# One Silu on ScalarE in place of tanh and a VectorE product, in the scan stage of a three-stage kernel

## The chip, the cores and the metric

One core of a Trainium2 chip runs the whole kernel. The metric is the device time of one execution in microseconds. Three executions of the kernel before took 2125.57, 2129.16 and 2130.06 us.

## What is computed

The model is one block over 32 sequences of 64 tokens, width 512: a cross attention, a selective scan (Mamba) and a feed-forward stage, each with its residual. The change lies in the scan. Cut to what matters:

```python
xz = einsum('bld,ed->ble', xn, in_proj_w)          # 2 x 1024 channels
x_inner, z = split(xz, 2)
xc = silu(causal_conv(x_inner, conv_w, 4 taps) + conv_b)   # this is u
dt, B, C = softplus(...), ..., ...                  # from x_proj(xc)
h = exp(dt * A) * h + (dt * u) * B                  # 16 states per channel
y = sum(h * C) + D_param * u
out = einsum('ble,de->bld', y * silu(z), out_proj_w) + residual
```

silu(v) is v times sigmoid(v), which is also v/2 times (tanh(v/2) + 1).

## The kernel before, in words

The scan stage is the function mamba. It goes over 8 groups (NG) of 256 tokens (TG, four sequences). The 1024 channels lie as 8 chunks (EC) of 128 partitions; in the preparation they are handled as four pairs of chunks (NP, PAIR). A group is 32 slots; slot s scans 4 states (NQ) of chunk s // 4. Each engine has its own instruction stream, written out by hand in `group`: in every slot it does its part of the scan, and then, by the lists of slots XSLOT, ZSLOT and so on, a piece of the preparation of the next group (`prepare`). The streams meet only at semaphores, and every engine works in order. The first group is prepared ahead of the loop; groups 1 to 7 are prepared while the group before is scanned.

One slot of the scan: ScalarE writes exp(dt*A) into one of two banks of psA (`decays`, line 1134 the zeros at the starts of the sequences, line 1138 four Exps), two slots ahead; GpSimd writes dt*u*B into a ring of eight tiles hs (`drive`, L947); VectorE scans (L1037), and multiplies with C (`read_out`, L1045), or, in the slots of POOLED (s % 8 in 1, 4, 6), GpSimd does that (L964); TensorE adds the states of a chunk in psY (L1304) with the matrix half_ident, the identity times one half, behind u times D (L1294, diag_skip). `gate` (L1052) multiplies psY with zs. The bank of psA comes free with the scan in a POOLED slot and with the product with C in the others.

The preparation of the x half of a pair: PE projects into psP (L1326, slots 3, 7, 11, 15 in XSLOT), ScalarE pads and applies the last tap (`pad`, L1167 and L1170), VectorE adds three taps (`convolve`, L1016, two slots later), ScalarE takes the tanh (`tanh_x`, L1176), and VectorE makes u (`finish_u`, L1023, another slot later). All taps and the bias are halved at the start (L993), so that psP holds half of the argument of silu, and u = (tanh + 1) * psP. The z half: PE projects (slots 19, 23, 26, 29 in ZSLOT), ScalarE takes tanh(z/2) (`tanh_z`, L1182), and VectorE makes zs = (tanh + 1) * z two slots later (`finish_z`, L1007). That is twice silu(z); the matrix half_ident and diag_skip, made on GpSimd (L262 to L265), take the half back. Between the two halves come `rows_out` (L1218), and in slots 21 to 31 the softplus of the next group: `soften` (Abs L1192, Exp L1195, Ln L1197, once per half of the channels), `rectify` (L1212, Relu) and `softplus` on VectorE (L1029). The next group's norm (L1148) and the copies of its turned input (L1161) lie in slots 0 to 2. psP is one bank, which the pairs of x, the pairs of z and one rectified pair use in turn: PE waits for u_made or zs_made before it writes the next.

Of the kernel before, what the change touches and what calls it, by code (L numbers as in the profile page):

```python
# [12 lines left out]
P = 128  # L13
# [71 lines left out]
def xattn(nc, io, c, xres, statsout, w):  # L85
# [6 lines left out]
    with ExitStack() as ctx:  # L92
# [119 lines left out]
        @block.gpsimd  # L212
        def _(pool):
            def split_ctx(u, p):

                if not (type(u) is int and u < 2):
                    pool.wait_ge(qblk_made, u - 1)
                pool.wait_ge(ctx_in[p], (u - p) * 8 + 16)
                pool.sem_inc(pool_turns, 1)
                pool.tensor_copy(ctx_hi[p].bitcast(F32R), ctx_raw[p]).then_inc(ctx_hi_made, 1)  # L220
                pool.wait_ge(ctx_hi_made, u + 1)
                pool.tensor_tensor(ctx_lo[p].bitcast(F32R), ctx_raw[p], ctx_hi[p], ALU.subtract).then_inc(ctx_split, 1)

            split_ctx(0, 0)
            for p in range(2):
                pool.memset(qblk[p][:], 0.0).then_inc(prefilled, 1)
                pool.memset(val[p][:, :, :, DH:DH + 1], 1.0).then_inc(prefilled, 1)
            split_ctx(1, 1)
            pool.wait_ge(veps_made, 1)
            pool.tensor_tensor(rstd[:, 0:4], veps[:, 0:4], c["mhalf"][:, 0:4], ALU.pow).then_inc(rstd_made, 1)  # L230
            pool.wait_ge(prefilled, 4)

            def spread_q(u, p, second):

                pool.wait_ge(ctx_split, min(u + 2, U) if type(u) is int else u + 2)
                pool.wait_ge(qT_made, u + 1)
                if second:
                    pool.wait_ge(s_done, BLK * (u - 1))
                pool.sem_inc(pool_turns, 1)
                for j in range(4):  # L240
                    r = slice(DH * j, DH * j + DH)
                    ins = pool.tensor_copy(qblk[p][r, :, :, j, :], qT[r, :, :].rearrange("p c (b t) -> p c b t", b=BU))  # L242
                ins.then_inc(qblk_made, 1)

            spread_q(0, 0, False)
            pool.wait_ge(qblk_made, 1)
            pool.wait_ge(veps_made, 2)
            pool.tensor_tensor(rstd[:, 4:U], veps[:, 4:U], c["mhalf"][:, 4:U], ALU.pow).then_inc(rstd_made, 1)
            split_ctx(2, 0)
            spread_q(1, 1, False)  # L250
            with pool.Fori(1, U // 2 - 1) as i:
                for p in range(2):
                    split_ctx(2 * i + p + 1, 1 - p)
                    spread_q(2 * i + p, p, True)
            split_ctx(U - 1, 1)
            spread_q(U - 2, 0, True)
            spread_q(U - 1, 1, True)

            mamba_powers(pool, c, w, range(0, KNOWN), 0)
            pool.wait_ge(w["in"], 64)  # L260
            skip = w["vec"][:, DC + EC * (KC + 3):DC + EC * (KC + 4)]
            pool.tensor_scalar(w["half"][:], c["ident"][:], 0.5, None, ALU.mult).then_inc(w["tables_made"], 1)  # L262
            pool.wait_ge(w["tables_made"], 1)
            for k in range(EC):
                ins = pool.tensor_scalar(w["diag"][:, k, :], w["half"][:], skip[:, k:k + 1], None, ALU.mult)  # L265
            ins.then_inc(w["tables_made"], 1)
        @block.vector
        def _(dve):
# [469 lines left out]
def mamba_tensors(nc, ctx, win_at, win):  # L738

    def sb(name, shape, dt=F32):  # L740
        return ctx.enter_context(nc.sbuf_tensor(name, shape, dt))

    w = {
        "win_at": win_at, "win": win, "wout": sb("woutT", [P, EC, D]), "xproj": sb("xprojT", [P, EC, 2 * NS + 1]),
        "decay": sb("decay", [P, EC, NS]), "vec": sb("vec", [P, DC + EC * (KC + 4)]),
        "mv": sb("mv_mamba", [P, U, 2]), "small": sb("ln_small", [P, 6, U]),
        "half": sb("half_ident", [P, P]), "diag": sb("diag_skip", [P, EC, P]),
    }
    for name in ("in", "win_in", "win_scaled", "tables_made", "sums_made", "powers_made"):
        w[name] = ctx.enter_context(nc.semaphore("mamba_" + name))  # L750
    return w
# [62 lines left out]
def mamba(nc, io, c, xres, statsin, statsout, w, w1_in):  # L814

    with ExitStack() as ctx:
# [3 lines left out]
        def sem(name):  # L820
# [10 lines left out]
        xnT = sb("xnT", [P, DC, TG])  # L831
        xpad = sb("xpad", [P, PAIR, BG, L + KC - 1])
        log1p = sb("log1p", [P, EARLY, TG])[:]
        thx, thz = sb("thx", [P, PAIR, TG]), sb("thz", [P, PAIR, TG])
        half, diag = w["half"], w["diag"]
        uT = [sb(f"uT{p}", [P, EC, TG]) for p in range(2)]
        zs = [sb(f"zs{p}", [P, EC, TG]) for p in range(2)]
        dtT, duT = sb("dtT", [P, EC, TG]), sb("duT", [P, EC, TG])
# [15 lines left out]
        yr_made, y_turned, xnT_made = sem("yr_made"), sem("y_turned"), sem("xnT_made")  # L854
        xt_done, zt_done, xp_done, ns_done, out_done = (sem(n) for n in (
            "xt_done", "zt_done", "xp_done", "ns_done", "out2_done"))
        xpad_made, xth_made, zth_made, xss_made, soft_made, dA_made = (sem(n) for n in (
            "xpad_made", "xth_made", "zth_made", "xss_made", "soft_made", "dA_made"))
        conv_made, u_made, zs_made, dt_made, scan_made, hc_made, gate_made, out_read, xres_made = (sem(n) for n in (
            "conv_made", "u_made", "zs_made", "dt_made", "scan_made", "hc_made", "gate_made", "out2_read", "xres_made"))  # L860
        du_made, dbu_made = sem("du_made"), sem("dbu_made")
# [127 lines left out]
        def _(dve):  # L989
# [9 lines left out]
                mamba_norm(dve, link, w, statsin, range(KNOWN, U), 1 + n)  # L999
            dve.sem_inc(ready, 1)  # L1000

            def finish_z(g, j, p, first):

                dve.wait_ge(zth_made, NP * g + j + 1)
                if not first:
                    dve.wait_ge(out_done, 2 * (g - 1))
                dve.scalar_tensor_tensor(zs[p][:, PAIR * j:PAIR * j + PAIR, :], thz[:], 1.0, zbank(g, j), ALU.add, ALU.mult).then_inc(zs_made, 1)  # L1007

            def convolve(g, j):

                dve.wait_ge(xpad_made, NP * g + j + 1)
# [5 lines left out]
                    if t < KC - 2:  # L1017
                        link(ins)
                ins.then_inc(conv_made, 1)

            def finish_u(g, j, p):
                dve.wait_ge(xth_made, NP * g + j + 1)
                dve.scalar_tensor_tensor(uT[p][:, PAIR * j:PAIR * j + PAIR, :], thx[:], 1.0, bank(g, j), ALU.add, ALU.mult).then_inc(u_made, 1)  # L1023

            def softplus(g, j):

# [36 lines left out]

            def prepare(g, s, p):

                first = type(g) is int and g < 2
                first0 = type(g) is int and g == 0
                if s - 2 in XSLOT:
                    convolve(g, XSLOT.index(s - 2))
                if s - 2 in ZSLOT and not first0:  # L1070
                    finish_z(g, ZSLOT.index(s - 2), p, first)
                when = SSLOT[0:2] + SSLOT_FIRST if first0 else SSLOT
                if s in when:
                    softplus(g, when.index(s))

            def complete(g, s, p):
                if s - 3 in XSLOT:
                    finish_u(g, XSLOT.index(s - 3), p)

            def group(g, p, before=True, after=True):  # L1080
                for s in range(SLOTS):
# [9 lines left out]
                        prepare(g + 1, s, 1 - p)  # L1091
                    if s in KEPT:
                        read_out(g, s)
                    if after:
                        complete(g + 1, s, 1 - p)

            for j in range(NP):
                convolve(0, j)
                finish_u(0, j, 0)
                if j == 2:  # L1100
                    finish_z(0, 0, 0, True)
            for j in range(1, NP - 1):
                finish_z(0, j, 0, True)
            softplus(0, 0)
            softplus(0, 1)
            finish_z(0, NP - 1, 0, True)
            group(0, 0, before=False)
            with dve.Fori(0, NG // 2 - 1) as i:
                ch.enter(i, 2 * 2 * NP)
# [9 lines left out]
        def _(act):  # L1119
# [51 lines left out]
                                         scale=tap[:, k, KC - 1:KC])  # L1171
                ins.then_inc(xpad_made, 1)

            def tanh_x(g, j):
                act.wait_ge(conv_made, NP * g + j + 1)
                act.activation(thx[:], bank(g, j), ACT.Tanh).then_inc(xth_made, 1)  # L1176

            def tanh_z(g, j, first):
                act.wait_ge(zt_done, NP * g + j + 1)
                if j or not first:  # L1180
                    act.wait_ge(zs_made, NP * g + j)
                act.activation(thz[:], zbank(g, j), ACT.Tanh, scale=0.5).then_inc(zth_made, 1)  # L1182

            def soften(g, half, part):

# [34 lines left out]
            def prepare(g, s, p):  # L1220
# [3 lines left out]
                if s in XSLOT:  # L1224
                    pad(g, XSLOT.index(s))
                if s - 2 in XSLOT:
                    tanh_x(g, XSLOT.index(s - 2))
                if s in CSLOT:
                    carry(g, CSLOT.index(s))
                if s == PSLOT[1]:  # L1230
                    rows_out(g)
                if s in ZSLOT:
                    tanh_z(g, ZSLOT.index(s), first)
                when = MSLOT[0:2] + MSLOT_FIRST if first else MSLOT
                if s in when:
                    rectify(g, when.index(s))
# [23 lines left out]
                turned(0, a, True)  # L1260
            for j in range(NP):
                pad(0, j)
                tanh_x(0, j)
                if j == 2:
                    tanh_z(0, 0, True)
                if 0 < j < NP - 1:
                    carry(0, j - 1)
            tanh_z(0, 1, True)
            rows_out(0)
            soften(0, 0, 0)  # L1270
            rectify(0, 0)
            soften(0, 0, 1)
            tanh_z(0, 2, True)
            soften(0, 0, 2)
            rectify(0, 1)
            tanh_z(0, 3, True)
            act.wait_ge(ready, 3)
            for s in range(LEAD):
                decays(0, s)
# [9 lines left out]
        def _(pe):  # L1289
# [6 lines left out]
            def add_states(g, s):  # L1296
# [4 lines left out]
                else:  # L1301
                    pe.wait_ge(hc_made, count(KEPT, g, s))
                for n in range(NQ):
                    ins = pe.matmul(psY[:, k % 2, 0:TG], half[:], hs[:, s % RING, n, :],  # L1304
                                    start=False, stop=(SUMMED.index(s) % 4 == 3 and n == NQ - 1))
                ins.then_inc(ns_done, 1)

# [92 lines left out]
            project_z(0, 2)  # L1400
            pe.wait_ge(zs_made, 1)
            project_z(0, 3)
            pe.wait_ge(w["tables_made"], 2)
            group(0, 0, before=False)
            with pe.Fori(0, NG // 2 - 1) as i:
                for p in (1, 0):
# [542 lines left out]
```

## Time and profile before

| | |
|---|---|
| median of 3 executions | 2129.16 us |
| the profiled execution, its own time | 2133.01 us |
| its span in the profile | 2131.2 us |
| mean granted clock of TensorE | 0.939 |
| PE, PEld busy | 86%, 67% |
| VectorE busy | 75% |
| ScalarE busy | 57% |
| GpSimd busy | 53% |
| scan stage | from about 796 us to about 1850 us |

Busy shares over the whole span are means over three stages with different limits. For the scan stage the rows of a stretch within it are to be read. In the profile PE is TensorE's matmul, PEld its weight load, DVE VectorE, ACT ScalarE, POOL GpSimd. In a row of the timeline the first number is the start, the second the time until the last of the merged instructions has ended; the bracket is the idle time of the engine ahead of the row and what ended it. Neighbours on one engine overlap by some hundredths of a microsecond.

### The profile page before, as it was taken

To read this page: it belongs to the slowest core of one execution; us is meant where nothing else is said; L and a number is where in the kernel's file an instruction comes from. 1 tells how busy PE (TensorE), PEld (TensorE's weight loads), DVE (VectorE), ACT (ScalarE), POOL (GpSimd) and SP (SyncE) were. 2 spreads that over 40 slices of the span, in tenths; PEclk is the share of its full clock that TensorE was granted. 3 is DMA by queue.
4 is the path that set the end of the run, shared out by engine and by line. 5 is a ranking of instruction groups with operands and counts; after the bars stand their busy time and mean duration, and the time that the engine had idled before them with its cause. 6 is when DMAs were issued, how large, how long until landed. Compare 5 with 4: busy or idle time off the path is not lost. (4 is left out here: it accounts for less than half of the span.)

```text
span 2131.2 us, 27443 instructions
## 1 busy us (share of the span) xinstructions
PE 1842.4 (86%) x8873; PEld 1431.7 (67%) x8910; DVE 1591.8 (75%) x2044; ACT 1218.1 (57%) x2569; POOL 1136.1 (53%) x601
## 2 busy tenths in 40 slices
PE   5899899999989977798989899898999988449998
PEld 4788788888878855576766667666676766225554
DVE  5545644545555454899999999999998999588886
ACT  2333333333333455777685857668585765378886
POOL 3212211121221021989798978979887899125443
PEclk9899999999999988899999999999999999779999
DMA  7010000000000012011020201102020130400000
GB/s 271 1 34 26 20 20 20 20 20 27 32 20 20 0 79 83 0 43 40 4 79 1 84 1 43 40 4 81 0 82 1 34 128 1 156 32 21 16 21 25
DMA packets 27435, 86.74 MB, mean 41 GB/s; under 512 B 4408, under 2 KB 5696, under 8 KB 23616
## 3 DMA queue, kind: packets, MB, share of 16 engines
q1 hardware_dynamic: 27328, 85.45, 11.2%
q8 instruction: 50, 0.82, 0.2%
q14 instruction: 57, 0.47, 0.1%
HBM read 80.98 MB, written 4.46 MB: 40 GB/s over the span
## 5 line engine op out<-in xcount | busy, mean ns | idle before, releaser
L947 POOL TENSOR_TENSOR hs<-duT,bc 128x1024 f32<-128x1024 f32 x256 | 597.6, 2359 | 34.5 <-PE psY L1304 32.7
L1304 PE MATMUL psY<-hs,half_ident 128*128 128x256 f32 x2048 | 512.5, 404 | 97.2 <-DVE hs L1045 96.9
L1304 PEld LDWEIGHTS psY<-hs,half_ident 128*128 128x128 f32 x2048 | 409.5, 202 | 188.5 <-DVE hs L1045 119.3
L1138 ACT ACTIVATE psA<-dtT,decay 128x252 f32<-128x252 f32 x1024 | 423.4, 459 | 0.2
L1037 DVE TENSOR_TENSOR_SCAN psA<-psA,hs 128x1024 f32<-128x1024 f32 x160 | 365.9, 2287 | 16.8 <-ACT psA L1138 13.4
L355 DVE TENSOR_REDUCE nmax<-psS 128x2 f32<-128x512 f32 x128 | 88.3, 691 | 275.6 <-PE psS L604 275.2
L472 ACT ACTIVATE prob<-psS,nmax 128x256 f32<-128x256 f32 x256 | 107.2, 470 | 312.3 <-DVE nmax L355 312.3
L964 POOL TENSOR_TENSOR hs<-hs,bc 128x1024 f32<-128x1024 f32 x96 | 226.2, 2356 | 84.0 <-DVE hs L1037 84.0
L242 POOL COPY qblk<-qT 32x512 f32<-32x512 f32 x64 | 38.8, 606 | 398.4 <-DVE qT L348 396.4
L1037 DVE TENSOR_TENSOR_SCAN hs<-psA,hs 128x1024 f32<-128x1024 f32 x96 | 218.8, 2279 | 6.0 <-ACT psA L1138 6.0
L1326 PE MATMUL psP<-xnT,winT 128*128 128x256 f32 x928 | 215.9, 386 | 5.6 <-DVE zs L1007 2.4
L1326 PEld LDWEIGHTS psP<-xnT,winT 128*128 128x128 f32 x928 | 179.1, 194 | 38.5 <-DVE zs L1007 5.3
L1045 DVE TENSOR_TENSOR hs<-psA,bc 128x1024 f32<-128x1024 f32 x160 | 194.9, 1218 | 3.9 <-issue 0.2
L632 PE MATMUL psO<-val,probT 128*128 128x66 f32 x1024 | 133.6, 275 | 40.6 <-DVE on L369 40.5
L1134 ACT COPY psA<-nil 128x16 f32<-128x16 f32 x256 | 44.1, 172 | 208.9 <-DVE hs L1045 195.7
L632 PEld LDWEIGHTS psO<-val,probT 128*128 128x128 f32 x1024 | 127.6, 196 | 44.2 <-DVE on L369 43.6
L604 PE MATMUL psS<-kT,qblk 128*128 128x256 f32 x512 | 144.8, 408 | 0.0
L220 POOL CAST ctx_hi<-ctx_raw 128x2048 fp32r<-128x2048 f32 x16 | 31.8, 1987 | 193.1 <-DMA ctx_raw<-in_ctxT 193.1
L1318 PE MATMUL psO<-woutT,zs 128*128 128x512 f32 x256 | 116.1, 593 | 1.4 <-DVE xres L1059 0.9
L1596 POOL TENSOR_TENSOR hg<-hh,g3B 128x512 f32<-128x512 f32 x64 | 81.5, 1274 | 60.5 <-DVE hh L1655 60.4
L591 PE MATMUL psK<-ctx_hi,wkv_hi 128*128 128x512 f32 x256 | 92.2, 487 | 16.1 <-DVE wkv_lo L276 16.1
L604 PEld LDWEIGHTS psS<-kT,qblk 128*128 128x128 f32 x512 | 93.1, 200 | 9.7
(232 smaller groups left out, 3176.2 us busy)
## 6 DMA issues: line engine op xcount, KB each, us to landing
bc<-ssm_rows SPq DMA_DIRECT2D x64, 512.0 KB, 4.0
ctx_raw<-in_ctxT SPq DMA_DIRECT2D x16, 1024.0 KB, 4.8
w_raw<-in_w SPq DMA_DIRECT2D x2, 4096.0 KB, 18.5
xres<-in_x SPq DMA_DIRECT2D x4, 1024.0 KB, 15.2
winT<-in_win SPq DMA_DIRECT2D x1, 4096.0 KB, 12.4
winT<-in_w SPq DMA_DIRECT2D x1, 4096.0 KB, 15.9
out_x<-out_row SPq DMA_DIRECT2D x16, 256.0 KB, 2.0
wkv_raw<-in_wkvT SPq DMA_DIRECT2D x2, 1024.0 KB, 10.8
```

Of the source, the lines that this page charges most:

```text
L472: ins = act.activation(prob[:, i % 2, j, :], psS[:, i % 2, j * LC:(j + 1) * LC], ACT.Exp, bias=nmax[:, i % 2, j:j + 1])
L591: ins = pe.matmul(psK[:, k % 2, :], still.bitcast(F32R), moving.bitcast(F32R), start=(n + m == 0), stop=(n == 2 and m == DC - 1))
L604: ins = pe.matmul(psS[:, i % 2, j * LC:(j + 1) * LC], qblk[p][:, k, b, 2 * j:2 * j + 2, :].rearrange("p h t -> p (h t)"), kT[p][:, k, b * ...
L632: ins = pe.matmul(o_pairs[:, q // DC, q % DC, :], probT[:, i % 2, 2 * j + m, :], val[p][:, 2 * b + m, 2 * q:2 * q + 2, :].rearrange("p h e ...
L947: pool.tensor_tensor(hs[:, s % RING], duT[:, s // 4, :].unsqueeze(1).to_broadcast([P, NQ, TG]), bc[:, 0, q * NQ:(q + 1) * NQ, :], ALU.mult ...
L964: pool.tensor_tensor(h, h, bc[:, 1, q * NQ:(q + 1) * NQ, :], ALU.mult).then_inc(hc2_made, 1)
L1037: dve.tensor_tensor_scan(b if s in POOLED else a, a, b, 0.0, ALU.mult, ALU.add).then_inc(scan_made, 1)
L1045: dve.tensor_tensor(hs[:, s % RING], psA[:, s % 2].rearrange("p n b t -> p n (b t)"), bc[:, 1, q * NQ:(q + 1) * NQ, :], ALU.mult).then_inc ...
L1138: ins = act.activation(psA[:, s % 2, n, :, 1:L], d, ACT.Exp, scale=decay[:, k, m:m + 1])
L1304: ins = pe.matmul(psY[:, k % 2, 0:TG], half[:], hs[:, s % RING, n, :], start=False, stop=(SUMMED.index(s) % 4 == 3 and n == NQ - 1))
L1318: ins = pe.matmul(psO[:], zs[p][:, k, a * P:(a + 1) * P], w["wout"][:, k, :], start=(k == 0), stop=(k == EC - 1))
L1326: ins = pe.matmul(out, w["win"][:, m, k * P:(k + 1) * P], xnT[:, m, :], start=(m == 0), stop=(m == DC - 1))
```

## The change

ScalarE evaluates Silu straight from the bank of PSUM into uT (with the scale 2, as the taps stay halved) and into zs. thx, thz, their two semaphores, and VectorE's finish_u and finish_z are gone; u_made and zs_made are now counted up by ScalarE, and ScalarE's z silu takes over the wait for out_done. zs is silu(z) and no longer twice that, so the sums over states take the plain identity, and diag_skip is made from it.

```diff
-            pool.tensor_scalar(w["half"][:], c["ident"][:], 0.5, None, ALU.mult).then_inc(w["tables_made"], 1)
-            pool.wait_ge(w["tables_made"], 1)
             for k in range(EC):
-                ins = pool.tensor_scalar(w["diag"][:, k, :], w["half"][:], skip[:, k:k + 1], None, ALU.mult)
+                ins = pool.tensor_scalar(w["diag"][:, k, :], c["ident"][:], skip[:, k:k + 1], None, ALU.mult)
...
-            def finish_z(g, j, p, first):
-
-                dve.wait_ge(zth_made, NP * g + j + 1)
-                if not first:
-                    dve.wait_ge(out_done, 2 * (g - 1))
-                dve.scalar_tensor_tensor(zs[p][:, PAIR * j:PAIR * j + PAIR, :], thz[:], 1.0, zbank(g, j), ALU.add, ALU.mult).then_inc(zs_made, 1)
...
-            def finish_u(g, j, p):
-                dve.wait_ge(xth_made, NP * g + j + 1)
-                dve.scalar_tensor_tensor(uT[p][:, PAIR * j:PAIR * j + PAIR, :], thx[:], 1.0, bank(g, j), ALU.add, ALU.mult).then_inc(u_made, 1)
...
-            def tanh_x(g, j):
+            def silu_x(g, j, p):
                 act.wait_ge(conv_made, NP * g + j + 1)
-                act.activation(thx[:], bank(g, j), ACT.Tanh).then_inc(xth_made, 1)
-
-            def tanh_z(g, j, first):
+                act.activation(uT[p][:, PAIR * j:PAIR * j + PAIR, :], bank(g, j), ACT.Silu, scale=2.0).then_inc(u_made, 1)
+
+            def silu_z(g, j, p):
                 act.wait_ge(zt_done, NP * g + j + 1)
-                if j or not first:
-                    act.wait_ge(zs_made, NP * g + j)
-                act.activation(thz[:], zbank(g, j), ACT.Tanh, scale=0.5).then_inc(zth_made, 1)
+                if not (type(g) is int and g < 2):
+                    act.wait_ge(out_done, 2 * (g - 1))
+                act.activation(zs[p][:, PAIR * j:PAIR * j + PAIR, :], zbank(g, j), ACT.Silu).then_inc(zs_made, 1)
...
-                    ins = pe.matmul(psY[:, k % 2, 0:TG], half[:], hs[:, s % RING, n, :],
+                    ins = pe.matmul(psY[:, k % 2, 0:TG], c["ident"][:], hs[:, s % RING, n, :],
                                     start=False, stop=(SUMMED.index(s) % 4 == 3 and n == NQ - 1))
```

The places in the streams stay: silu_x stands in ScalarE's `prepare` where tanh_x stood, silu_z where tanh_z stood.

## Rows read from the trace of the kernel before

**Rows 1.** Busy time of each engine in a steady stretch; clock, DMA share and GB/s last.
```profile
1164.00:1281.00 117.00, 102.69 (x428) 79.03 (x427) 110.48 (x97) 82.40 (x199) 100.75 (x45) 0.99 0.11 39
```

**Rows 2.** Timeline of ScalarE: slot 26, and slots 19 to 4 a group later.
```profile
1199.64 0.57 ACT L1182 ACTIVATE thz<-psP 128x512 f32<-128x512 f32 x1
...
1302.49 0.60 ACT L1182 ACTIVATE thz<-psP 128x512 f32<-128x512 f32 x1 [2.19 <-PE psP L1326]
...
1305.08 0.17 ACT L1134 COPY psA<-nil 128x16 f32<-128x16 f32 x1 [0.35 <-DVE hs L1045]
...
1315.07 1.65 ACT L1138 ACTIVATE psA<-dtT,decay 128x252 f32<-128x252 f32 x4
1316.74 1.28 ACT L1197 ACT_TABLE_LOAD   x1
1318.03 1.06 ACT L1197 ACTIVATE log1p<-log1p 128x1024 f32<-128x1024 f32 x1
...
1319.17 1.28 ACT L1138 ACT_TABLE_LOAD   x1
...
1323.75 0.57 ACT L1182 ACTIVATE thz<-psP 128x512 f32<-128x512 f32 x1
...
1325.74 0.18 ACT L1134 COPY psA<-nil 128x16 f32<-128x16 f32 x1 [0.47 <-DVE hs L1045]
...
1327.94 0.18 ACT L1134 COPY psA<-nil 128x16 f32<-128x16 f32 x1 [0.43 <-DVE hs L1037]
...
1332.58 0.17 ACT L1134 COPY psA<-nil 128x16 f32<-128x16 f32 x1 [0.88 <-DVE hs L1045]
...
1351.94 0.18 ACT L1134 COPY psA<-nil 128x16 f32<-128x16 f32 x1 [1.60 <-DVE hs L1045]
```

**Rows 3.** Waits from 1050 to 1750 us: total us, times, longest.
```profile
ACT psA L1134 <- DVE hs L1045: 132.6, 79, 3.2
...
DVE psP L1016 <- ACT psP L1170: 13.0, 15, 1.7
DVE psA L1037 <- ACT psA L1138: 10.2, 11, 1.5
...
DVE zs L1007 <- ACT thz L1182: 6.1, 4, 1.9
```

**Rows 4.** Timeline of VectorE: the scans of slots 8, 22 and 2.
```profile
1246.83 2.29 DVE L1037 TENSOR_TENSOR_SCAN psA<-psA,hs 128x1024 f32<-128x1024 f32 x1
...
1304.97 2.28 DVE L1037 TENSOR_TENSOR_SCAN hs<-psA,hs 128x1024 f32<-128x1024 f32 x1
...
1348.17 2.30 DVE L1037 TENSOR_TENSOR_SCAN psA<-psA,hs 128x1024 f32<-128x1024 f32 x1 [1.21 <-ACT psA L1138]
```

**Rows 5.** VectorE's groups by line, 1050 to 1750 us: busy us, mean ns, idle before.
```profile
L1007 DVE SCALAR_TENSOR_TENSOR zs<-thz,psP 128x512 f32<-128x512 f32 x24 | 16.1, 669 | 6.1 <-ACT thz L1182 6.1
L1023 DVE SCALAR_TENSOR_TENSOR uT<-thx,psP 128x512 f32<-128x512 f32 x20 | 13.5, 676 | 0.0
```

**Rows 6.** Timeline of ScalarE in slots 5 and 6: decays, tanh of x, decays.
```profile
1240.48 1.65 ACT L1138 ACTIVATE psA<-dtT,decay 128x252 f32<-128x252 f32 x4
1242.08 0.57 ACT L1176 ACTIVATE thx<-psP 128x512 f32<-128x512 f32 x1
...
1242.68 1.65 ACT L1138 ACTIVATE psA<-dtT,decay 128x252 f32<-128x252 f32 x4
```

**Rows 7.** ScalarE's groups by line, whole span: the table loads of the scan stage.
```profile
L1197 ACT ACT_TABLE_LOAD x16 | 20.5, 1283 | 0.3
L1138 ACT ACT_TABLE_LOAD x15 | 19.2, 1283 | 0.1
...
L1182 ACT ACT_TABLE_LOAD x1 | 1.3, 1283 | 0.0
```

**Rows 8.** Timeline of ScalarE at the start of the feed-forward stage: load, then waiting Tanh.
```profile
1892.49 1.28 ACT L1741 ACT_TABLE_LOAD   x1
1894.45 0.69 ACT L1741 ACTIVATE th<-psG,kk 128x512 f32<-128x512 f32 x1 [0.68 <-PE psG L1822]
```

More of the change, by code:

```diff
@@ L746, in mamba_tensors @@
         "mv": sb("mv_mamba", [P, U, 2]), "small": sb("ln_small", [P, 6, U]),
-        "half": sb("half_ident", [P, P]), "diag": sb("diag_skip", [P, EC, P]),
+        "diag": sb("diag_skip", [P, EC, P]),
     }
@@ L833, in mamba @@
         log1p = sb("log1p", [P, EARLY, TG])[:]
-        thx, thz = sb("thx", [P, PAIR, TG]), sb("thz", [P, PAIR, TG])
-        half, diag = w["half"], w["diag"]
+        diag = w["diag"]
         uT = [sb(f"uT{p}", [P, EC, TG]) for p in range(2)]
@@ L856, in mamba @@
             "xt_done", "zt_done", "xp_done", "ns_done", "out2_done"))
-        xpad_made, xth_made, zth_made, xss_made, soft_made, dA_made = (sem(n) for n in (
-            "xpad_made", "xth_made", "zth_made", "xss_made", "soft_made", "dA_made"))
+        xpad_made, xss_made, soft_made, dA_made = (sem(n) for n in (
+            "xpad_made", "xss_made", "soft_made", "dA_made"))
         conv_made, u_made, zs_made, dt_made, scan_made, hc_made, gate_made, out_read, xres_made = (sem(n) for n in (
@@ L1064, in prepare @@
             def prepare(g, s, p):
-                first = type(g) is int and g < 2
                 first0 = type(g) is int and g == 0
@@ L1069, in prepare @@
                     convolve(g, XSLOT.index(s - 2))
-                if s - 2 in ZSLOT and not first0:
-                    finish_z(g, ZSLOT.index(s - 2), p, first)
                 when = SSLOT[0:2] + SSLOT_FIRST if first0 else SSLOT
@@ L1074, in prepare @@
                     softplus(g, when.index(s))
-            def complete(g, s, p):
-                if s - 3 in XSLOT:
-                    finish_u(g, XSLOT.index(s - 3), p)
             def group(g, p, before=True, after=True):
@@ L1093, in group @@
                         read_out(g, s)
-                    if after:
-                        complete(g + 1, s, 1 - p)
             for j in range(NP):
                 convolve(0, j)
[L1099 to L1103, printed above, removed]
             softplus(0, 0)
             softplus(0, 1)
-            finish_z(0, NP - 1, 0, True)
             group(0, 0, before=False)
@@ L1226, in prepare @@
                 if s - 2 in XSLOT:
-                    tanh_x(g, XSLOT.index(s - 2))
+                    silu_x(g, XSLOT.index(s - 2), p)
                 if s in CSLOT:
@@ L1232, in prepare @@
                 if s in ZSLOT:
-                    tanh_z(g, ZSLOT.index(s), first)
+                    silu_z(g, ZSLOT.index(s), p)
                 when = MSLOT[0:2] + MSLOT_FIRST if first else MSLOT
@@ L1262, in _ @@
                 pad(0, j)
-                tanh_x(0, j)
+                silu_x(0, j, 0)
                 if j == 2:
-                    tanh_z(0, 0, True)
+                    silu_z(0, 0, 0)
                 if 0 < j < NP - 1:
                     carry(0, j - 1)
-            tanh_z(0, 1, True)
+            silu_z(0, 1, 0)
             rows_out(0)
@@ L1272, in _ @@
             soften(0, 0, 1)
-            tanh_z(0, 2, True)
+            silu_z(0, 2, 0)
             soften(0, 0, 2)
             rectify(0, 1)
-            tanh_z(0, 3, True)
+            silu_z(0, 3, 0)
             act.wait_ge(ready, 3)
@@ L1402, in _ @@
             project_z(0, 3)
-            pe.wait_ge(w["tables_made"], 2)
+            pe.wait_ge(w["tables_made"], 1)
             group(0, 0, before=False)
```

## The prediction

> **What bounds the kernel now.** I read the views in this order: busy time by stretch, the table of waits, the groups of VectorE and of ScalarE, and then the timeline of one group of 256 tokens, ScalarE and VectorE side by side. The diff touches the scan stage alone (about 796 to 1850 us of the span).
>
> A steady stretch of it [rows 1] shows VectorE busy for 110 of 117 us, PE 103, POOL 101 and ScalarE 82. VectorE looks like the bound and ScalarE like the engine with room. The same sub-step of two successive groups starts 124.1 us apart (1199.64 and 1323.75) [rows 2]; there are eight groups, and seven of them carry the preparation of the next, where the edits lie.
>
> The reader is to see next that ScalarE's room isn't where it is wanted. It waited 132.6 us in 700 for VectorE to hand back a bank of psA [rows 3], but VectorE waited for ScalarE too: 13.0 us for the padded input, 10.2 us for the decays of the scans that stay in psA, 6.1 us for thz [rows 3]. In the timeline of ScalarE from slot 19 to slot 1 of the next group [rows 2] the room is a few slivers: 0.35, 0.47, 0.43 and 0.88 us. All the rest is back to back, and at the end of this stretch a scan waits for its decays (1348.17, 1.21 us) [rows 4]. So the stage has two parts: slots 2 to 18, where VectorE (with PE behind it) sets the pace, and slots 19 to 1, where ScalarE does. The second part holds four of the eight silus.
>
> **What goes.** On VectorE eight products per group, of 669 and 676 ns [rows 5]. One starts 0.60 us before the next instruction, so a group loses 8 x 0.6 = 4.8 us of VectorE's work, and the stage 7 x 4.8 = 34 us. With the waits for thz (6.1 us in 5.6 groups) it is 5.9 us per group at best. That is the whole gain. On POOL one 128x128 product goes, before the stage, where POOL later waits for VectorE anyway: nothing. TensorE's ones (the identity for the halved identity) have the same shape: nothing.
>
> **What stays.** The eight tanhs become eight Silu evaluations of the same 128x512 out of PSUM. The tanh took 0.57 us (1242.08) [rows 6]; I take the same for Silu. Its output goes to uT or zs in SBUF as thx did. Silu of the x half carries an immediate scale of 2, as the z tanh carried 0.5: nothing.
>
> **What moves.** u_made and zs_made now come from ScalarE. For x the silu sits one slot ahead of where VectorE's product was, so PE's next project_in is released no later than before, if no load stands in front. ScalarE's z silu takes over the wait for out_done of the group before, which was met in slot 13 at the latest, long before slot 19: nothing. The wait of thz for its buffer disappears: ScalarE showed no idle time for it [rows 3], so nothing.
>
> **What comes: function tables.** The rows show three functions that need a table here: Exp, Tanh and Ln. Tanh stands between Exps without a load (1242.08 directly behind the decays) [rows 6]. Ln has a load in front, and the next Exp has another: 16 at the Ln, 15 at the decays and one at thz [rows 7], that is, one on each side of all 16. Copy, Identity, Relu and Abs never had one. How Silu stands to Exp no row shows. Its bounds are 0 loads (like Tanh) and two per silu (like Ln); each silu in a group has decays before and behind it, with only Copy, Identity, Relu or another Exp between, so it is 16 per group or none. I take 16: Silu is neither of the pair seen to share, and the one other kind of function the rows show next to Exp, Ln, pays on both sides every time. With Tanh gone, Exp must still be reached from wherever Silu is. The Trainium skill (ScalarE: Activation LUTs, section "Table sets: the hidden batching unit") says that each set holds one expensive function and cheap fillers, Tanh among those of Exp's set; by that, Silu and Exp would be in two sets, which no row here shows.
>
> The price of a load: the decays end at 1316.72, the load starts at 1316.74, lasts 1.28, and Ln starts at 1318.03 [rows 2], 1.31 us after the end of the work before, where an unswitched neighbour starts 0.05 before it (1240.48 + 1.65 against 1242.08) [rows 6]. So 1.36 us each, 2.7 per silu, 22 us of ScalarE per group. The Trainium skill (same page, "What ACT_TABLE_LOAD costs") gives 1283 ns, which the trace has exactly, and a drain of about 1380 ns on top, which the trace doesn't show (0.02 us ahead of the load). An estimate by the page: a silu would cost 5.3 us, not 2.7, and the added time be about double; the trace decides.
>
> **Where a load is hidden.** In the last stage the load of Tanh ran at 1892.49 while its Tanh was still waiting for PE [rows 8]: the load stands ahead of the wait, so a silu that waits gets its first load free. The load back to Exp stands behind the small copy that opens the decays, ahead of the four Exps (1319.17) [rows 2], and has no such cover.
>
> Now slot by slot, with before's times.
> - First z silu (slot 19): it waited 2.19 us for PE (1302.49) [rows 2], so one load is hidden, and one delays the decays of slot 22 by 1.36 us. The tanh's start plus 0.5, plus 0.1 and 1.65 us of decays, is 1304.74, and VectorE's scan began at 1304.97 [rows 4]: a slack of 0.2 us, and VectorE, rid of its product there, only waits the earlier.
> - Second z silu (slot 23): 2.7 us, less the idle 0.35: by slot 27, +3.7 us.
> - Third (slot 26): 2.7, less idle 0.47 and 0.43 and, before the fourth, 0.88: +4.7.
> - Fourth (slot 29, where soften's Exp follows): +2.7, so +7.4 at the decays of slots 0 to 2. Only in slot 4 did ScalarE wait for VectorE again (1.60 us, 1351.94). By then VectorE has been held at the scan of slot 2, which already waited for ScalarE (1348.17) [rows 4]; what it doesn't do any more (4 z products) was spent in waiting. So +7.4 us per group stays.
> - The x silus (slots 5, 9, 13, 17): ScalarE was done with the decays behind the tanh of slot 5 at 1244.3 [rows 6] and will be at 1247.1; VectorE, 0.6 us earlier without its product, asks for them at 1246.2 (1246.83 before, [rows 4]) and waits 0.9: +0.3 net, and the same in slot 13. In slots 9 and 17 ScalarE was waiting for VectorE ahead of the next decays (that is most of the 132.6 us of [rows 3]), which covers the loads, but the 0.6 us won go into the wait for PE's next projection. Together about +0.5.
>
> Sum of a group: 7.4 + 0.5 = 7.9 us; seven groups: 55 us. The prologue, where the silus of group 0 aren't among decays, has three more loads on the way to the first scan (Exp of soften, the third z silu, the first decays; the first silu's is hidden behind VectorE's taps): 3 x 1.3 = 4 us. Total +59 us.
>
> The profiled execution took 2133.0 us (span 2131.2), 0.2% over the median of the three runs, 2129.2. 2133.0 + 59 = 2192; against the median, **2188 us**.
>
> Bounds inside this case: if VectorE gets its 0.6 us back in all four x sub-steps and the slivers of idle grow with it, a group costs 5 us (7.4 + 0.5 less 4 x 0.6, and a little more), in all +39 to 2168; if the second x and the fourth x silu stall as the first does, and PE's late starts add, 11 us, +81 to 2210. A lower granted clock for PE, which stood at 0.99 here [rows 1] and would idle 8 us more per group, could add some us more: PE's 103 of 117 leave room for a tenth. On the low side another silu's first load may fall into a wait (1.3 x 7 = 9 us). Own range 2160 to 2222.
>
> **Rivals.**
> - *No loads: Silu shares Exp's table.* For: Tanh does [rows 6]. Against: Ln doesn't [rows 7]. Then VectorE's 5.9 us per group count in the part where it sets the pace (4 x 0.6 = 2.4) and, where ScalarE does, only the slivers (0.35 + 0.47 + 0.43 + 0.88 = 2.1 us) at most count. 2.4 to 5.4 us, middle 3.9, times 7: -27 us, 2102. This is the case on the other side; it decides itself at one point, whether an Exp behind a Silu loads. Chance 0.09.
> - *Loads, but in ScalarE's idle time.* 132.6 us in 5.6 groups is 23.5 us per group, as much as the 22 us of loads. For: the total. Against: that idle time lies in slots 2 to 18. If half of the z loads were covered too, 3.7 us less the 2.4 to 4.8 us of the products: -1.1 to +1.3 per group, times 7, + 4: 2125 to 2142. Chance 0.04, half of it within 0.2%.
> - *Exp and Ln from one table once Tanh is gone.* The present choice changes tables at each Ln and back [rows 7]; if the choice looks for the table that serves the longest run, Tanh's absence could let one serve both. Four loads per group less, 5.5 us of slots 23 to 31: 7.9 - 5.5 = 2.4, times 7, + 4: 2150. For: nothing else keeps Tanh's table. Against: from the Ln of slot 30 to the next Tanh in slot 5 there were only Exps, and even there the table was changed behind the Ln. The rule is the Trainium skill's (same page, "Table sets"): one set holds Exp and Ln, one load for both; the trace disagrees so far. Chance 0.03.
> - *All in line.* Every load on the path, nothing hidden: 16 x 1.36 x 7 + 4 = 156 us, 2285. Against: the waits in [rows 2, 8]. It would need VectorE to wait at each of the eight silus. Chance 0.05.
> - The forecast: 0.79.
>
> **How the numbers follow.** About 0.2%, 4 us, is what a measurement of this kernel can tell from no change. Faster: 0.09. Same: 0.03. Slower: 0.88. The range must leave out no more than 0.2: the forecast's own and the case of one table for Exp and Ln hold that, 2150 to 2225.
>
> **What would show it.** Loads: about 112 + 4 more than the 35 of before, each 1283 ns, in front of each silu and of the Exp behind it. VectorE's waits for the decays (10.2 us in 700 in the one group of rows) rise to some 40 or more, mostly in slots 22 to 2; ScalarE's busy share in a steady stretch rises from 0.70 to near 0.85, VectorE's falls below 0.86; the distance of groups becomes about 132 us. The first load of the first z silu runs during its wait for PE. Wrong would be: no loads at the silus (then 2102), or a group distance at 125 or above 140.

## The result, and the profile after

The changed kernel took 2191.05 us (median of 4, 2189.33 to 2193.58) beside 2127.36 for the kernel before (2122.64 to 2130.06): a ratio of 1.030, 95% interval 1.0277 to 1.0323. That is 64 us slower; 59 were forecast. The profiled execution took 2190.12 us, its span is 2188.3; against the profiled execution of the kernel before (span 2131.2) it is 57.1 us longer.

The page's first part for the changed kernel, and the busy time in a steady group of it (beside [rows 1]; clock, DMA share and GB/s last):

```profile
PE 1852.0 (85%) x8873; PEld 1436.2 (66%) x8910; DVE 1557.7 (71%) x1980; ACT 1371.1 (63%) x2685; POOL 1137.2 (52%) x600
```

```profile
1216.00:1350.00 134.00, 114.16 (x458) 87.77 (x456) 112.50 (x93) 108.13 (x227) 106.81 (x48) 0.94 0.10 34
```

VectorE has shed its 34 us (1591.8 before, by the page), and ScalarE has gained 153. In a group of 134 us VectorE is now busy for 112.5 and ScalarE for 108.1: shares of 0.84 and 0.81, where [rows 1] had 0.94 and 0.70. No engine is near full; they wait for each other. The granted clock, 0.99 and 0.94 in these two stretches, is hardly a cause: over most of the stage (860 to 1740 us) it was 0.95 before and 0.94 after, while PE was busy for 750 us in place of 780.

Where ScalarE's time comes from, in its groups by line over the whole span (beside [rows 7]):

```profile
L1109 ACT ACT_TABLE_LOAD x58 | 74.4, 1283 | 0.3
...
L1153 ACT ACT_TABLE_LOAD x30 | 38.5, 1283 | 5.8 <-PE psP L1297 5.3
...
L1147 ACT ACT_TABLE_LOAD x29 | 37.2, 1283 | 0.5
...
L1168 ACT ACT_TABLE_LOAD x16 | 20.5, 1283 | 0.3
L1166 ACT ACT_TABLE_LOAD x15 | 19.2, 1283 | 0.2
```

ACT_TABLE_LOAD is the instruction with which ScalarE changes its table of functions. L1147 is the silu of x, L1153 that of z, L1109 the decays, L1166 and L1168 the Exp and the Ln of the softplus. They are 148 loads, where the scan stage had 32 before: 116 more, 112 in the seven steady groups and 4 in the prologue. A Silu itself takes 0.60 us, the tanh took 0.57.

What these loads do to VectorE is in the table of waits, 1050 to 1750 us (beside [rows 3]):

```profile
DVE psA L1023 <- ACT psA L1109: 60.9, 36, 3.2
ACT psA L1105 <- DVE hs L1031: 58.2, 42, 2.6
...
DVE hs L1023 <- ACT psA L1109: 24.0, 11, 4.3
...
DVE psP L1006 <- ACT psP L1141: 15.8, 10, 2.0
```

Before, the two kinds of scan waited 10.2 us [rows 3] and

```profile
DVE hs L1037 <- ACT psA L1138: 4.8, 4, 1.2
```

15 us in all for their decays; now they wait 85 us. ScalarE's own idle time for banks of psA fell from 132.6 to 58.2.

Where in the group the waits lie is in the timeline. ScalarE at the first three z silus of one group (beside [rows 2]):

```profile
1329.68 1.28 ACT L1153 ACT_TABLE_LOAD   x1 [1.22 <-PE psP L1297]
1330.97 0.60 ACT L1153 ACTIVATE zs<-psP 128x512 f32<-128x512 f32 x1
...
1331.65 1.28 ACT L1109 ACT_TABLE_LOAD   x1
...
1342.85 1.28 ACT L1153 ACT_TABLE_LOAD   x1
1344.14 0.60 ACT L1153 ACTIVATE zs<-psP 128x512 f32<-128x512 f32 x1
1344.76 1.28 ACT L1166 ACT_TABLE_LOAD   x1
...
1356.08 1.28 ACT L1153 ACT_TABLE_LOAD   x1
```

and VectorE in the same group, its scans that waited, slots 8 and 16 first, then 22, 26, 27, 29 and 0:

```profile
1275.57 2.30 DVE L1023 TENSOR_TENSOR_SCAN psA<-psA,hs 128x1024 f32<-128x1024 f32 x1 [0.80 <-ACT psA L1109]
...
1310.89 2.30 DVE L1023 TENSOR_TENSOR_SCAN psA<-psA,hs 128x1024 f32<-128x1024 f32 x1 [0.80 <-ACT psA L1109]
...
1334.63 2.29 DVE L1023 TENSOR_TENSOR_SCAN hs<-psA,hs 128x1024 f32<-128x1024 f32 x1 [2.63 <-ACT psA L1109]
...
1349.01 2.30 DVE L1023 TENSOR_TENSOR_SCAN psA<-psA,hs 128x1024 f32<-128x1024 f32 x1 [2.64 <-ACT psA L1109]
...
1354.41 2.30 DVE L1023 TENSOR_TENSOR_SCAN psA<-psA,hs 128x1024 f32<-128x1024 f32 x1 [1.06 <-ACT psA L1109]
...
1361.99 2.30 DVE L1023 TENSOR_TENSOR_SCAN psA<-psA,hs 128x1024 f32<-128x1024 f32 x1 [1.26 <-ACT psA L1109]
...
1374.62 2.30 DVE L1023 TENSOR_TENSOR_SCAN psA<-psA,hs 128x1024 f32<-128x1024 f32 x1 [3.10 <-ACT psA L1109]
```

In this group four x silus with eight loads made VectorE wait twice for 0.8 us. From the first z silu, with as many loads added, to slot 0 it waited 10.7 us.

The same Ln, that of slot 24, in the first and the last steady group gives the mean length of a group. Kernel before:

```profile
947.12 1.06 ACT L1197 ACTIVATE log1p<-log1p 128x1024 f32<-128x1024 f32 x1
...
1696.62 1.06 ACT L1197 ACTIVATE log1p<-log1p 128x1024 f32<-128x1024 f32 x1
```

Kernel after:

```profile
952.83 1.06 ACT L1168 ACTIVATE log1p<-log1p 128x1024 f32<-128x1024 f32 x1
...
1751.05 1.06 ACT L1168 ACTIVATE log1p<-log1p 128x1024 f32<-128x1024 f32 x1
```

749.5 and 798.2 us for six groups: 124.9 and 133.0 each, 8.1 us more.

### The profile page after: what moved, and what is told of

Its sections match the earlier page's. It is cut to its first block and busy times, and to the rows that moved or that the text cites. A ratio compares the mean times of both kernels' runs of the same rounds, so it can differ in the third digit from the quotient of the medians.

```text
span 2188.3 us, 27464 instructions
## 1 busy us (share of the span) xinstructions
PE 1852.0 (85%) x8873; PEld 1436.2 (66%) x8910; DVE 1557.7 (71%) x1980; ACT 1371.1 (63%) x2685; POOL 1137.2 (52%) x600
## 5 line engine op out<-in xcount | busy, mean ns | idle before, releaser
L1275 PE MATMUL psY<-hs,ident 128*128 128x256 f32 x2048 | 520.1, 409 | 140.2 <-DVE hs L1031 140.1
L1275 PEld LDWEIGHTS psY<-hs,ident 128*128 128x128 f32 x2048 | 414.8, 205 | 237.0 <-DVE hs L1031 166.2
L1109 ACT ACTIVATE psA<-dtT,decay 128x252 f32<-128x252 f32 x1024 | 423.6, 459 | 0.7
## 6 DMA issues: line engine op xcount, KB each, us to landing
wkv_raw<-in_wkvT SPq DMA_DIRECT2D x2, 1024.0 KB, 10.2
```

The costliest lines, as they stand in the source:

```text
L1109: ins = act.activation(psA[:, s % 2, n, :, 1:L], d, ACT.Exp, scale=decay[:, k, m:m + 1])
L1275: ins = pe.matmul(psY[:, k % 2, 0:TG], c["ident"][:], hs[:, s % RING, n, :], start=False, stop=(SUMMED.index(s) % 4 == 3 and n == NQ - 1))
```

## The experiments

Each is compared with runs of the kernel before that were made along with it on the same chip. The medians of those lie between 2127 and 2133 us, so two versions that were not run together are compared here by how far each lies above its own before; the changed kernel lies 64 us above. "Before" and "after" are the two kernels of this document.

**1. Take the loads away, leave the rest of the change.** In the changed kernel:

```diff
-  act.activation(uT[p][...], bank(g, j), ACT.Silu, scale=2.0)
+  act.activation(uT[p][...], bank(g, j), ACT.Tanh, scale=2.0)
...
-  act.activation(zs[p][...], zbank(g, j), ACT.Silu)
+  act.activation(zs[p][...], zbank(g, j), ACT.Tanh)
```

> The changed kernel with Tanh evaluated in place of Silu in both halves (so u and z are not the silu, and the output is not the reference's); everything else as in the changed kernel. Theory (the whole loss is table loads, and VectorE's freed time is worth something): no loads at the former silus, 35 loads in all, and the time falls below the kernel before by 17 to 38 us, about 2102. Rival (the loss comes with the move itself: ScalarE writing to SBUF, PE held longer at psP): the time stays above 2129, the more the larger that share of the 62 us is.

Measured 2117.98 us beside 2128.39: ratio 0.9944 (0.9926 to 0.9962). The loads at the silus are gone (35 in all, as before) and with them 74 us (64 above the kernel before, now 10 below it). So the whole loss is table loads, but for 0.02 us by which each Silu is longer than a Tanh, and the move by itself is a gain; but it is 10 us, not 27, out of 34 taken off VectorE. Its waits, 1050 to 1750 us, say where part of the rest went:

```profile
DVE psP L1006 <- ACT psP L1141: 19.9, 15, 1.9
DVE psA L1023 <- ACT psA L1109: 16.6, 21, 2.0
...
DVE hs L1023 <- ACT psA L1109: 7.7, 6, 1.5
```

VectorE waits 19.9 us for the padded input (13.0 in [rows 3]), which itself waits for PE (55.0 us; 48.0 before), and 24.3 for decays (15 before).

**2. The z half alone.** The kernel before with silu_z in place of tanh_z and finish_z, and w["half"] filled with the whole identity.

> The kernel before with only the z half changed: Silu of z straight into zs, no finish_z; x keeps tanh and finish_u. Theory (only loads in slots 19 to 31, where ScalarE sets the pace, are paid): 7 x 7.4 + 4 = +56, about 2184. Rival (loads cost the same wherever they stand): half of the loss, +32, about 2160.

Measured 2187.11 us, ratio 1.027 (1.0239 to 1.0301): 59 us above before.

**3. The x half alone.** The kernel before with silu_x in place of tanh_x and finish_u.

> The kernel before with only the x half changed: Silu of x straight into uT, no finish_u; z keeps tanh and finish_z. Theory: 7 x 0.5 = +3 to +4, about 2132, between 2120 and 2140, though 56 of the 112 extra loads are there. Rival (loads cost the same wherever they stand): +32, about 2160.

Measured 2133.84 us, ratio 1.0016 (0.9998 to 1.0033): 5 us above, hardly to be told from nothing. Experiments 2 and 3 have 60 and 58 loads more than before. As many loads cost 59 us in one place and 5 in the other, less what VectorE's products give back; together 64, which is the whole change. The 5 us are what is left after the x products' gain, which was not measured apart. If all 10 us of experiment 1 are theirs, the 58 x loads cost some 15 us by themselves, still far less than 58 x 1.36 = 79.

**4. One wait instead of two at the z silu.** In the changed kernel:

```diff
                 act.wait_ge(zt_done, NP * g + j + 1)
-                if not (type(g) is int and g < 2):
-                    act.wait_ge(out_done, 2 * (g - 1))
```

> The changed kernel with silu_z's wait for out_done taken out; it is met whenever zt_done is, since PE runs the output projection of that group ahead of the z projection in its one stream. With one wait left, the load should stand ahead of it in every group. Theory: the load of the first z silu runs while ScalarE waits for PE in all groups (in the changed kernel it came after the wait in three of six groups, idle 1.2, 1.2 and 2.9 us ahead of the load), and each of these groups gains up to 1.3 us: -3 to -5 us, about 2187. Rival (hiding that load is worth nothing, PE or VectorE is late anyway): 2191.

Measured 2185.68 us, ratio 1.0267 (1.0235 to 1.0299), 57 us above its before, where the changed kernel lies 64 above; the intervals of the two ratios overlap, so a gain of 5 to 6 us is likely and not shown. The timeline shows what became of the load at 1329.68 above, which waited for PE:

```profile
1328.92 1.28 ACT L1151 ACT_TABLE_LOAD   x1
1331.66 0.60 ACT L1151 ACTIVATE zs<-psP 128x512 f32<-128x512 f32 x1 [1.45 <-PE psP L1295]
```

The load runs first and the Silu does the waiting. In the changed kernel the load of slot 19 came behind the wait in three of six groups (idle 1.22, 1.22 and 2.86 us ahead of it); here it did in none. Why it came behind in every second group, no trace shows.

**5. The z loads without what the change takes off VectorE.** The kernel before with one word changed:

```diff
-                act.activation(thz[:], zbank(g, j), ACT.Tanh, scale=0.5).then_inc(zth_made, 1)
+                act.activation(thz[:], zbank(g, j), ACT.Silu, scale=0.5).then_inc(zth_made, 1)
```

> The kernel before with one word changed: ScalarE evaluates Silu instead of Tanh into thz; VectorE's product with thz stays (so zs is not twice the silu and the output is not the reference's). It has the loads of the z half without what the change takes off VectorE. Theory (in slots 19 to 31 ScalarE sets the pace, so the z products on VectorE are free there): the same as the z half alone, 2187, within 2180 to 2194. Rival (VectorE's products count there too, 4 x 0.6 x 7 = 17 us): about 2204.

Measured 2184.25 us, ratio 1.024 (1.0205 to 1.0274). It has the z loads of experiment 2 and four products more on VectorE in each group, and is no slower. The 17 us of the rival are out. From 1050 to 1750 us VectorE is busy for 10.8 us more than in experiment 2, waits for its decays 14.7 us less (56.4 and 71.1), and for thz 4.1: the products fill time that was spent in waiting.

The two runs differ in one thing more, which may hide a cost of some microseconds. In experiment 2 the load of slot 19 came behind the wait for PE in three groups. Here it never did: wherever the function waited, its load had run first, though from the second of these groups on two waits stand before it, as in the changed kernel. One of them, which has the place in the loop of those that came behind:

```profile
1589.99 1.28 ACT L1182 ACT_TABLE_LOAD   x1
...
1593.32 0.60 ACT L1182 ACTIVATE thz<-psP 128x512 f32<-128x512 f32 x1 [2.05 <-PE psP L1326]
```

**6. Two loads fewer, first try.** In the changed kernel:

```diff
-ZSLOT = [19, 23, 26, 29]
+ZSLOT = [19, 24, 26, 30]
```

> The changed kernel with the z silus (and PE's projections for them) of slots 23 and 29 moved to slots 24 and 30, where Ln follows directly: Exp, Silu, Ln, Exp with three loads in place of five around the same work, two loads fewer per group in the part where ScalarE sets the pace. Theory (each load there is paid in full, 1.36 us): 2 x 1.36 x 7 = -19 us, about 2172. Rival (VectorE or PE is late in that part by now as well): less than half of it, above 2182.

Measured 2190.69 us, ratio 1.0287 (1.0255 to 1.0319), 58 us above its before: no gain that is clear of the noise, though the loads at the softplus's Exp fell from 15 to 1. ZSLOT also places PE's projections, and the silus now found them late. ScalarE in the same part of a group:

```profile
1346.77 1.28 ACT L1153 ACT_TABLE_LOAD   x1
1351.46 0.60 ACT L1153 ACTIVATE zs<-psP 128x512 f32<-128x512 f32 x1 [3.40 <-PE psP L1297]
...
1376.96 0.60 ACT L1153 ACTIVATE zs<-psP 128x512 f32<-128x512 f32 x1 [1.20 <-PE psP L1297]
```

The expectation miscounted what was there: it is three loads in place of four at each of the two places (Silu, Ln, Exp against Silu, Exp, Ln, Exp), which makes the two fewer per group that it priced.

**7. Two loads fewer, ScalarE's silus alone moved.** As 6, but PE keeps its slots:

```diff
 ZSLOT = [19, 23, 26, 29]
+ZACT = [19, 24, 26, 30]
...
-                if s in ZSLOT:
-                    silu_z(g, ZSLOT.index(s), p)
+                if s in ZACT:
+                    silu_z(g, ZACT.index(s), p)
```

> As the run before it that moved z silus to slots 24 and 30, but PE's projections for them stay in slots 23 and 29, so that the silus find their input ready; only ScalarE's two silus move, ahead of Ln. In the run before it ScalarE stood 3.4 and 1.2 us at these silus waiting for PE. Theory (each load in slots 19 to 31 is paid in full and the earlier miss was this new wait): two loads fewer per group, -19 us against the changed kernel, about 2172. Rival (VectorE's softplus in slots 26 and 32 now waits for the later Ln and takes back what the loads gave): 2183 to 2195.

Measured 2172.83 us, ratio 1.0178 (1.0154 to 1.0203): 39 us above its before, where the changed kernel lies 64 above. The gain is 25 us by that, and 18 by the two medians alone. 14 loads fewer are 14 x 1.36 = 19 us. In this part of the group a load is paid in full, and experiment 6 had lost most of it again to the wait for PE: there ScalarE stood 23 us at its z silus from 1050 to 1750 us, here 9.

**8. No loads at all in the scan stage.** The kernel before, and the kernel of experiment 1, each with

```diff
-                    act.activation(log1p, log1p, ACT.Ln, bias=1.0).then_inc(soft_made, 1)
+                    act.activation(log1p, log1p, ACT.Tanh, bias=1.0).then_inc(soft_made, 1)
```

> The kernel before with Tanh in place of Ln in the softplus (so dt is wrong and the output is not the reference's): the scan stage is left without any table load. Theory (ScalarE sets the pace in slots 19 to 1): four loads fewer per group, 5.4 us of ScalarE, of which VectorE's waits for decays and thz (21 us in 5.6 groups, 3.7 per group) bound the gain: -20 to -26 us, about 2105. Rival (PE and GpSimd follow so closely that they take over): -10 us or less.

Measured 2106.92 us, ratio 0.987 (0.985 to 0.989), 27 us under its before (2133.43). Of VectorE's waits for decays and thz, 21 us in [rows 3] with the 4.8 of the pooled slots, there is left, 1050 to 1750 us:

```profile
DVE zs L1007 <- ACT thz L1182: 4.3, 3, 1.9
...
DVE psA L1037 <- ACT psA L1138: 0.6, 1, 0.6
```

> The changed kernel with Tanh in place of Silu and of Ln (output not the reference's): VectorE without the eight products, and no table load in the scan stage. Without the Ln change this gave 10 us over the kernel before, out of 34 us taken off VectorE. Theory (the rest was lost to ScalarE's pace in slots 19 to 1): now the z products count too, 15 to 20 us under the run without loads that keeps the products, about 2087. Rival (PE's projections set the pace of the x half and then of all): within 10 us of that run.

Measured 2090.27 us, ratio 0.9808 (0.9788 to 0.9828), 17 us under the run that keeps the products. The products are worth 10 us with the Ln's 32 loads in place and 17 without. That part of what VectorE was relieved of had gone into waits for ScalarE would fit this, but the two gains differ by no more than their noise (the interval of experiment 1 alone is 4 us to either side). Of the 34 us another 17 stay unaccounted for by loads; PE's projections are the nearest candidate (the wait for the padded input), which was not tried by itself.

**9. The kernel before with one softplus per group.** The loads that before has are paid too, so two attempts to drop half of them, with the tanhs kept. Both halves of the softplus of groups 1 to 7 go through one Exp and one Ln of 2048 elements, log1p holds all 8 chunks, and thx lies in its first pair:

```diff
-DSLOT = [[22, 23, 24], [28, 29, 30]]
+DSLOT = [22, 23, 24, 25]
-MSLOT = [21, 26, 29, 31]
+MSLOT = [21, 28, 30, 31]
-SSLOT = [26, 28, SLOTS, SLOTS + 1]
+SSLOT = [27, 29, SLOTS, SLOTS + 1]
```

> The kernel before, its tanhs kept, with the two halves of softplus of groups 1 to 7 done as one (Abs in slots 22 and 23, one Exp of 2048 in 24, one Ln of 2048 in 25; rectify and VectorE's softplus one or two slots later; thx lies in log1p to make room): two loads fewer per group, and one start of an instruction fewer of Exp and of Ln. Theory (ScalarE's work in slots 19 to 1 is the price of that part): 2 x 1.36 + 0.3 = 3 us per group, -21 us, about 2107. Rival (the long Exp and Ln in a row hold up the decays more than two loads did): within 5 us of before or above it.

Measured 2127.59 us beside 2132.42, ratio 0.9985 (0.9965 to 1.0006), not the 21 us of the theory. Then the same with the steps in slots 22, 24, 25 and 27, VectorE's softplus in 28 and 30, and rectify in 21, 29 and 31:

> The kernel before, its tanhs kept, with one softplus per group as in the run that merged the halves, but its steps spread: Abs in slots 22 and 24, Exp in 25, Ln in 27, VectorE's softplus in 28 and 30, rectify in 29 and 31. In the merged run VectorE waited for the Ln (0.9 us) and for the decays right behind it (0.5 and 1.2 us) in each group. Theory (two loads fewer are worth up to the 26 us that no loads at all were worth, if nothing waits on the Ln): 1.4 us per group at least, about 2118 beside 2130 of before. Rival (the freed time of ScalarE is lost to PE's and VectorE's waits for each other at psP): 2123 or above, no change.

Measured 2133.37 us beside 2128.93, ratio 1.0019 (1.0006 to 1.0033). Two loads per group went (18 in the stage in place of 32), nothing was won. VectorE's waits in the second, 1050 to 1750 us:

```profile
DVE dtT L1031 <- ACT log1p L1210: 13.7, 6, 2.3
...
DVE dtT L1031 <- ACT psO L1225: 7.1, 10, 0.8
```

They are 21 us of new waits for the long Ln and for the rectified input, as much as the waits for decays and thz had been. That the new waits took the gain back is what these rows suggest; a schedule without them was not found in two tries.

**10. The two mends of the changed kernel together** (experiments 4 and 7).

> The changed kernel with the two z silus moved beside Ln and the redundant wait for out_done taken out, both as in the runs before. Theory (the two effects touch different silus and add up): 2191 - 19 - 5 = 2167, still 1.7% above before. Rival (the load hidden in slot 19 is taken back in slots 24 and 30): 2173.

Measured 2168.03 us (2158.09 to 2172.68), ratio 1.0191 (1.0168 to 1.0213). Its median is near the 2167 expected, but it lies 39 us above its before, and so did experiment 7 (ratio 1.0178) without the second mend. So the one wait added nothing here that can be told from the noise, and 4 and 7 are not shown to add up. Of the versions with all eight silus these two are the fastest, and still 1.8 to 1.9% slower than the kernel before.

## Why the prediction was right, and where its steps were off

**The kind of the change.** The forecast rested on two loads per silu, and the rows have them: 116 more in all, as forecast, each 1283 ns. The choice between none and 16 per group was open in the rows of before. The rule of the Trainium skill (ScalarE: Activation LUTs, "Table sets: the hidden batching unit"), one expensive function to a set, pointed the right way, and the trace agrees with it: each Exp behind a Silu loads. The other rule of the Trainium skill (same section), that Exp and Ln can be served by one load, again isn't what happened: with Tanh gone from the stage, there are still 16 loads at the Ln and one at the Exp behind each. That rival is out.

**The price of a load.** 1.36 us was taken. Experiment 7 gives 18 to 25 us for 14 loads, 1.3 to 1.8 each. The drain of about 1380 ns (the Trainium skill, ScalarE: Activation LUTs, "What ACT_TABLE_LOAD costs") doesn't appear here either: the decays before the load end at 1342.83, the load starts at 1342.85, and its Silu at 1344.14.

**Where they are paid.** This was the step that carried the number. The z half was put at 56 us with the prologue and measured 59; the x half was put at 3 to 4 and measured 5. The wait of 0.9 us behind the silus of slots 5 and 13 is 0.80 in the trace, twice per group. Experiment 5 shows that the z products cost far less than their 17 us while ScalarE sets the pace, as argued. That the loads of x are mostly covered is shown by the sum alone: their cost and the products' gain were not measured apart.

**A group.** Forecast 7.9 us, measured 8.1.

**The prologue.** Forecast 4 us, from three more loads on the way to the first scan. The first scan, and the decays that it needs, began before at

```profile
845.30 1.66 ACT L1138 ACTIVATE psA<-dtT,decay 128x252 f32<-128x252 f32 x4
...
846.98 2.30 DVE L1037 TENSOR_TENSOR_SCAN psA<-psA,hs 128x1024 f32<-128x1024 f32 x1 [0.96 <-ACT psA L1138]
```

and in the changed kernel at

```profile
848.46 1.66 ACT L1109 ACTIVATE psA<-dtT,decay 128x252 f32<-128x252 f32 x4
...
850.15 2.30 DVE L1023 TENSOR_TENSOR_SCAN psA<-psA,hs 128x1024 f32<-128x1024 f32 x1 [4.25 <-POOL hs L944]
```

The scan began 3.2 us later, and as VectorE's first instruction of the stage came 0.76 us earlier in this execution (795.08 beside 795.84), the prologue grew by 3.9 us. The bracket names GpSimd, because its second tile ended at 850.15. But the first scan needs only the first: GpSimd began at 845.51 and takes 2.3 us for each, so that one was there at 847.8, while the decays ended at 850.12. The scan waited for the decays, with three more loads ahead of them, as forecast.

**Steps that missed.** First, "so a silu that waits gets its first load free" did not hold in every group: in three of six the load of slot 19 came after the wait for PE. Experiment 4 puts that at 5 to 6 us, not clear of the noise. It doesn't explain that the forecast of 2188 was 3 us short of 2191.05, which is within the spread of single executions; of the profiled pair it was 2 us too high (59 beside 57.1).

Second, the size of the rival without loads: 27 us of gain were worked out, 10 were measured. The term at fault is the x products, put at their full 2.4 us per group, and the slivers on top. The same prediction had said of slots 9 and 17 that the time won there goes into waiting for PE's projections, and then didn't apply it to the rival; with it, 2 x 0.6 x 7 = 8 us are left, near the 10 measured. The rows of experiment 1 fit this, with 6.9 us more of waits for the padded input, and 9.3 more for decays; how the missing 17 us divide was not measured.

Third, ScalarE's share was put near 0.85 and is 0.81; the forecast's own terms, 0.70 of 124 us and 22 us of loads in 132 us, would have given 0.83.

The prediction also named a lower granted clock as a possible cost of some microseconds: over the stage it fell from 0.95 to 0.94; what that cost was not measured apart.

The rival in which the loads fall into ScalarE's idle time was wrong for z and nearly right for x: the totals (23.5 us idle, 22 us of loads per group) said nothing; the place said all.

## What to carry to other kernels

Before a function is swapped on ScalarE, list the functions that stand before and behind it in the stream: a fused function that isn't in its neighbours' table costs two loads, 2.7 us here, against the 0.6 us of VectorE that it saved. Price each load by the slot it falls in: find the stretch where ScalarE runs back to back and the other engine waits for it, since there a load was paid in full here, and elsewhere it was mostly covered. If such a function has to stay, put it beside another change of table (experiment 7) and move only that instruction, not its producer, and look in the timeline whether its load runs ahead of its wait or behind it.

## What was not expected of the hardware

A table load can come ahead of its function's wait for a semaphore or behind it, and the same line of the program did both. In the changed kernel the load of slot 19 came behind the wait in three of six groups (1.22 us idle, then 1.28 of load), and ahead of it in two others (2.17 and 1.48 us idle behind the load). With one wait in place of two it was never behind (load at 1328.92, then 1.45 us idle). The number of waits doesn't decide it alone: experiment 5 has two, and its load was never behind either (load at 1589.99, then 2.05 us idle). What does stays open.

And a load less was worth little or nothing where it made a consumer's input later: of the 19 us that 14 loads cost on ScalarE, experiment 6 showed no clear gain, and neither did the two tries of experiment 9.
